# Cross attention's prologue: weight splits in four parts on two engines, and a new order of value and key projections

**Profiler page.** One profiled execution on the slowest core, in us unless ns is written; L12 is line 12 of the kernel. 1 busy time (PEld: TensorE's weight loads), 2 busy tenths in 40 slices (PEclk: granted clock), 3 DMA queues, 4 the chain that ended last, 5 costly groups with the idle time before them and its releaser, 6 DMA issues.

```text
span 365.2 us, 7533 instructions; the slowest of 8 cores (357.7 to 365.2 us)
## 1 busy us (share of the span) xinstructions
PE 333.1 (91%) x3018; PEld 234.7 (64%) x3040; DVE 237.6 (65%) x402; ACT 200.1 (55%) x309; POOL 182.0 (50%) x118
## 2 busy tenths in 40 slices
PE   8797689999999998789799989999999997997993
PEld 8474545995697577678596644554555554555982
DVE  0665565656665667856405369656989999677753
ACT  2555047767777765777144233842776866673600
POOL 6217006655555564553135900970499999765001
PEclk9899799999999999989898999999999999999999
DMA  6997512310340135996299999997999999910000
GB/s 131 345 267 163 144 48 59 93 31 17 79 96 10 30 89 99 227 236 280 73 302 319 339 326 334 375 333 235 301 328 334 341 345 337 388 58 3 3 0 29
DMA packets 17220, 68.89 MB, mean 189 GB/s; under 512 B 4684, under 2 KB 4876, under 8 KB 10786
## 3 DMA queue, kind: packets, MB, share of 16 engines
q1 hardware_dynamic: 16658, 68.13, 60.0%
q0 software_dynamic: 528, 0.28, 0.4%
HBM read 61.37 MB, written 0.26 MB: 169 GB/s over the span
## 4 chain that ended last, share of the span: by engine, by line
PE 36%; DVE 6%; POOL 4%; issue 2%; ACT 2%; DVEq 0%
PE ma_psV L244 6%; PE sa_bank L244 4%; POOL halves L216 4%; DVE halves L216 3%; PE ma_psY L53 3%; PE ma_psY L54 2%; PE ma_psY L55 2%; PE ma_quad L264 2%; PE ff_bank L244 2%; PE ma_psV L54 2%; PE ma_psV L55 2%; PE ma_psV L53 2%; PE ff_bank L53 2%; PE ff_bank L54 1%; PE ff_bank L55 1%
## 5 line engine op out<-in xcount | busy, mean ns | idle before, releaser
L634 POOL TENSOR_TENSOR xa_pT<-xa_probs,xa_pT 128x512 bf16<-128x512 f32 x55 | 64.0, 1163 | 71.8 <-ACT xa_pT L782 71.8
L216 POOL TENSOR_TENSOR halves<-raw,halves 128x2048 bf16<-128x2048 f32 x13 | 63.5, 4896 | 32.2 <-ACT halves L204 32.2
L204 ACT CAST halves<-raw 128x2048 bf16<-128x2048 f32 x25 | 47.4, 1903 | 16.6 <-PE ma_psV L55 9.5
L828 DVE TENSOR_REDUCE xa_row_max<-xa_psS 128x1 f32<-128x512 f32 x64 | 42.9, 687 | 20.4 <-PE xa_psS L660 20.4
L780 ACT ACTIVATE xa_probs<-xa_psT 128x512 f32<-128x512 f32 x64 | 38.2, 599 | 29.5 <-PE xa_psT L672 28.6
L53 PE MATMUL xa_psP<-halves,context 128*128 128x128 bf16 x256 | 46.8, 225 | 0.0
L54 PE MATMUL xa_psP<-halves,context 128*128 128x128 bf16 x256 | 46.7, 225 | 0.0
L55 PE MATMUL xa_psP<-halves,context 128*128 128x128 bf16 x256 | 46.7, 225 | 0.0
L216 POOL TENSOR_TENSOR halves<-context,halves 128x2048 bf16<-128x2048 f32 x7 | 34.1, 4891 | 22.2 <-DVE ma_pT L1298 18.0
L782 ACT ACTIVATE xa_pT<-xa_psT 128x512 bf16<-128x512 f32 x60 | 35.7, 595 | 0.0
L216 DVE TENSOR_TENSOR halves<-raw,halves 128x2048 bf16<-128x2048 f32 x12 | 32.5, 2705 | 1.6 <-ACT halves L204 1.6
(11 more groups left out here) (251 smaller groups left out, 756.6 us busy)
## 6 DMA issues: line engine op xcount, KB each, us to landing
raw<-in_stream SPq DMA_DIRECT2D x32, 1024.0 KB, 15.0
context<-in_stream SPq DMA_DIRECT2D x16, 1024.0 KB, 15.5
xa_k_lanes<-xa_k_hi SPq DMA_DIRECT2D x64, 64.0 KB, 2.0
xa_k_lanes<-in_ctx SPq DMA_DIRECT2D x4, 512.0 KB, 8.7
xa_v_parts<-in_ctx SPq DMA_DIRECT2D x4, 512.0 KB, 15.2
xa_k_lanes<-xa_k_lo SPq DMA_DIRECT2D x32, 64.0 KB, 2.0
xa_wqo<-in_xattn_wq SPq DMA_DIRECT2D x1, 1024.0 KB, 10.9
xa_wqo<-in_xattn_wo SPq DMA_DIRECT2D x1, 1024.0 KB, 8.0
```

Source lines behind the costliest of these rows:

```text
L204: (self.nc.scalar.copy(hi, raw) if by == "act" else self.nc.gpsimd.tensor_scalar(hi, raw, 1.0, None, ALU.mult)).then_inc(self.high_done, 1)
L216: engine.tensor_tensor(lo, self.raw[i % self.slots], hi, ALU.subtract).then_inc(self.low_done[by], 1)
L634: nc.gpsimd.tensor_tensor(block_of(1, k), probs[:, k, :], block_of(0, k), ALU.subtract).then_inc(s.sem_low["pool"], 1)
L828: nc.vector.tensor_reduce(row_max[:, a % 2, k:k + 1], src, AX.X, ALU.max).then_inc(s.sem_drained["S", "dve"], 1)
```

**Timings so far.**

- time, median of 3 runs: 368.63 us (366.91 to 371.64)
- profiled execution, its own time: 366.98 us
- its span on the slowest core (cores 357.7 to 365.2): 365.2 us
- TensorE matmul busy: 333.1 us (91%)
- VectorE, ScalarE, GpSimd busy: 237.6, 200.1, 182.0 us
- stage 30 to 45 us: PE busy, clock, DMA share: 10.00 of 15 us, 0.84, 0.61
- stage 45 to 60 us: PE busy, clock, DMA share: 13.18 of 15 us, 0.93, 0.18
- stage 100 to 150 us: PE busy, clock, DMA share: 48.23 of 50 us, 1.00, 0.35

**Task.**

```python
def _L0_xattn_ref(value, key, query, key_padding_mask, Wq, bq, Wk, bk, Wv, bv, Wo, bo):
    q = _split_heads(query @ Wq + bq, b)
    k = _split_heads(key @ Wk + bk, b)
    v = _split_heads(value @ Wv + bv, b)
    logits = jnp.einsum('bhqd,bhkd->bhqk', q, k) / jnp.sqrt(jnp.asarray(DEPTH, q.dtype))
    logits = jnp.where(key_padding_mask[:, None, None, :], logits, NEG_INF)
    attn = jax.nn.softmax(logits, axis=-1)
    out = jnp.einsum('bhqk,bhkd->bhqd', attn, v)
    out = out.transpose(0, 2, 1, 3).reshape(b, -1, D_MODEL)
    return out @ Wo + bo
...
x = x + _L0_xattn_ref(ctx_1024, ctx_1024, _layernorm(x, axis=-1), mask, Wq, bq, Wk, bk, Wv, bv, Wo, bo)
x = x + _L0_attn_ref(_layernorm(x, axis=-1), W_qkv, W_out)
x = x + _L0_ffn_ref(_layernorm(x, axis=-1), ...)
```

**Patch.** The key and the value weights are split in three parts each (group 0, group 1, groups 2 and 3) instead of two; the last part of each is subtracted by GpSimd. The last context block's two casts are separated, and stand in front of and behind the third key block; the third value block is projected in front of the last key block, and the fourth in front of the last two scores of head 0. Half of the query weights and the last value weights are loaded only after the second shipment of keys. The first head's first two turns (transposed scores) and exps move into the prologue, each exp waiting only for the weight splits that read its buffer.

```diff
@@ cross_order
-    yield "weight", 2, 0
+    yield "weight", 3, 0
     yield "norm", 0, 0
...
     yield from project("k", 0, 1)
     yield "context", 2, 1
     yield "queries", 0, 0
+    yield from project("v", 0, 1)
     yield "context", 3, 0
-    yield "v_half", 0, 1
-    yield "v", 0, 1
+    yield from project("k", 0, 2)
     yield "context", 3, 1
-    yield from split("v", 0, 1)
-    yield from project("k", 0, 2)
+    yield "v_half", 0, 2
+    yield "v", 0, 2
+    yield from split("v", 0, 2)
     yield from project("k", 0, 3)
     yield "weight", 1, 0
     yield "score", 0, 0
     yield "score", 0, 1
-    yield from project("v", 0, 2)
+    yield "v_half", 0, 3
+    yield "v", 0, 3
+    yield "weight", 2, 0
     yield "score", 0, 2
     yield "score", 0, 3
     yield "peak", 0, 0
-    yield from project("v", 0, 3)
-    yield "weight", 3, 0
+    yield "k_half", 1, 0
+    yield from split("v", 0, 3)
     yield "lanes", 0, 0
+    yield "weight", 4, 0
     yield "score", 1, 0
     yield "score", 1, 1
-    yield "k_half", 1, 0
+    yield "turn", 0, 0
     yield "k", 1, 0
+    yield "weight", 5, 0
     yield "score", 1, 2
+    yield "turn", 0, 1
+    yield "low", 0, 0
     yield "score", 1, 3
     yield "peak", 1, 0
     yield from split("k", 1, 0)
...
-            yield "turn", h, k
-            if h or k:
+            if h or k > 1:
+                yield "turn", h, k
+            if h or k > 1:
                 yield "low", h - (k == 0), (k - 1) % KC
@@ cross_attention
-    SPLITS = (("wk", 0, 1), ("wk", 1, G), ("wv", 0, 1), ("wv", 1, G))
+    SPLITS = (("wk", 0, 1), ("wk", 1, 2), ("wk", 2, G), ("wv", 0, 1), ("wv", 1, 2), ("wv", 2, G))
+    BY_POOL = (2, 5)
+    RAW_ENDS = {0: (0, 3), 1: (4,), 2: (1, 5)}
...
@@ sync
+            def load_queries(a):
+                cols = slice(D // 2 * a, D // 2 * (a + 1))
+                sp.dma_start(wqo[:, :, cols], t["wq"][:, :, cols]).then_inc(wq_in[a], 16)
...
-            load_weight(2)
+            load_weight(3)
...
-            sp.dma_start(wqo[:], t["wq"]).then_inc(wq_in, 16)
+            load_queries(0)
             load_context(2)
             load_context(3)
             load_weight(1)
...
                         if k == 0:
-                            load_weight(3)
+                            load_weight(2)
+                            load_weight(4)
                         else:
+                            load_weight(5)
+                            load_queries(1)
                             sp.dma_start(bv_row[:], ...)
                             sp.dma_start(bo_row[:], ...)
@@ gpsimd
+                elif kind == "weight" and a in BY_POOL:
+                    raw, hi, lo = part(a)
+                    pool.wait_ge(w_hi[a], 1)
+                    nc.gpsimd.tensor_tensor(lo, raw, hi, ALU.subtract).then_inc(w_lo[a], 1)
...
                         pool.wait_ge(*s.drained("turn", a, k))
+                        if (a, k) == (0, 0):
+                            pool.wait_ge(w_lo[2], 1)
@@ scalar
-                    if a == 0 and k == 0:
-                        for w in w_lo:
-                            act.wait_ge(w, 1)
+                    if a == 0 and k in RAW_ENDS:
+                        for i in RAW_ENDS[k]:
+                            act.wait_ge(w_lo[i], 1)
@@ vector
-                if kind == "weight":
+                if kind == "weight" and a not in BY_POOL:
```

More of the change, by code:

```diff
@@ L499, in cross_attention @@
         ctx_in, ctx_hi, ctx_lo = [sem(f"ctx_in{i}") for i in range(2 * KC)], sem("ctx_hi"), sem("ctx_lo")
-        wq_in, wo_in, norm_ready = sem("wq_in"), sem("wo_in"), sem("norm_ready")
+        wq_in, wo_in, norm_ready = [sem(f"wq_in{a}") for a in range(2)], sem("wo_in"), sem("norm_ready")
         q_hi, q_lo, q_in = sem("q_hi"), sem("q_lo"), [[sem(f"q_in{a}_{i}") for i in range(HG)] for a in range(2)]
@@ L703, in _ @@
                         pe.wait_ge(*s.drained("latents", 0, 0))
-                        pe.wait_ge(wq_in, 16)
+                    pe.wait_ge(wq_in[a], 16)
                     for gl in range(2):
@@ L711, in _ @@
                     out = psum["P"][s.bank("k", a, k)] if half else bank("k", a, k)
-                    if a < 2 and k == 0 and not half:
+                    if a < G - 1 and k == 0 and not half:
                         pe.wait_ge(w_lo[a], 1)
@@ L723, in _ @@
                     out = psum["P"][s.bank("v", a, k)] if half else bank("v", a, k)
-                    if a < 2 and k == 0 and not half:
-                        pe.wait_ge(w_lo[2 + a], 1)
+                    if a < G - 1 and k == 0 and not half:
+                        pe.wait_ge(w_lo[3 + a], 1)
                     for i in range(BLOCK // P // 2 * half, BLOCK // P // 2 * (half + 1)):
```

**Predicted.** TensorE's hold-ups bound the first 53 us; what follows, TensorE-bound and then loading, only shifts. 368.6 less 3.4 is 365.2 us, given as 365.0, range 361.8 to 368.4.

**Outcome.** Slower: a run takes 0.69% more time than it did.

The changed kernel takes 370.50 us (median of 20 runs, 368.54 to 372.13), the kernel before 368.51 us in the same comparison; the ratio is 1.0069, with a 95% interval of 1.005 to 1.0089. It is slower by 0.7%, where the forecast was 1% faster.

A forecast was written before the change was run, and what follows sets the result against it.

The forecast's parts named there:

- should only shift: Behind the prologue: what follows, TensorE-bound and then loading from the end of cross attention, only moves earlier, by about 3.4 us.
- The wait of 2.5 us for the second value block: Prologue: TensorE's 2.5 us wait for DVE to drain that block should go, as the third value block runs there.
- the fourth value block: Prologue: ends near 37.6 us instead of 47.05, saving its 5 us behind the pause for the last keys; some returns.
- the wait for row maxima: Prologue: TensorE waits 1.7 us for row maxima, the longest behind the 1.76 us value-weight split; some follow the pause.
- GpSimd's half-size split: Prologue: GpSimd's half-size weight splits estimated at 2.45 us each, the last ending near 52 us.
- The gain: Prologue: the loop over heads starts near 49.3 us instead of 52.7, about 3.4 us less.
- the first values: Loop over heads: values need the first low part near 54 us instead of 57.9; it follows at 53.3.
- it fits, but narrowly: GpSimd's last split ends near 52 us and the first low part comes at 53.3, just before values need it near 54.
- its way to 370 us: Prologue: last value weights arrive late, their cast stalls ScalarE and then GpSimd some 5 us, giving about 370; no separate chance.

The follow-up runs named there:

- the run with both edits: Changed kernel, last value weights loaded ahead of the second key shipment and first four stream loads issued at the last head's third turn: 370.13 us, ratio 1.0029.

**Why the prediction was wrong.**

- **The main cause.** The forecast let everything behind the prologue shift with it ("should only shift"), and that step failed: two losses behind the prologue took more than the prologue had gained. At the end of cross attention TensorE stood still for want of instructions, because the 16 KB block that it needed came late, through DMA queues full of data: 1.9 to 3.2 us on five cores of eight, where before three cores paused for 0.6 to 0.9 us. Behind the pause the granted clock fell to 0.62, mostly the lower level of 1.2 GHz, and on the slowest core the way from there to the next norm took 19.04 us instead of 15.33: 3.7 us, more than the 3.0 us that it had gained up to there. Then, in expert attention, the granted clock was 0.81 for 15.1 us, and this core lost another 2.6 us (125.53 instead of 122.90).
- **What shows the first loss.** TensorE stops at one and the same instruction on every paused core of a kernel, and on each of 19 such cores it ran on 2.2 to 2.7 us after the packet of an instruction block began. With the first 4 MB of the later layers' weights issued some 11 us later, the block came 3.6 to 8.4 us ahead of that instruction, no core paused, the way to the norm took 15.39 us on average instead of 17.79, and the kernel 0.9942 of the time of the kernel before (0.9907 to 0.9977), instead of 1.0069 (1.005 to 1.0089). With the value weights loaded earlier, all eight cores paused, by up to 4.6 us, and the time went to 1.0103, without a stretch at 0.81 in the profile, though with a prologue that had gained nothing.
- **What is known of the second.** It stands in the profile of the changed kernel, for 7 to 15 us on every core and 2.0 us of expert attention on average, and in none of the seven other profiles. The mean clocks of the cores say that most runs of the changed kernel had it. So the 1.3% (some 4.7 us) by which the delayed weights helped are not the pauses alone: of the 4.4 us that the two stages got shorter, 2.4 are from the stage of the pauses and 2.0 from that of the stretch, on average over the cores. Whether the change, the stream's timing or the chip of that comparison set the stretch off stays open.
- **The page that bears on it.** In the slow kernel no instruction block arrived for 11 us ahead of the pause, and the one that ended it began 0.4 us before it. The Trainium skill's page "Runtime: NRT & Kernel Launch", section "Instruction fetch mechanics", says that a sequencer fetches its instructions in 16 KiB blocks over a DMA queue of its own, the next block while it runs through the present one; the trace agrees on the size (24 blocks, 0.39 MB). It also calls the cost of a block boundary mostly hidden; here it was not, with pauses of 0.6 to 4.6 us.
- **What was right.** The wait of 2.5 us for the second value block went, the fourth value block ended at 38.17 us (forecast 37.6) instead of 47.05, and the wait for row maxima nearly went. GpSimd's half-size split took 2.12 us (estimated 2.45).
- **What was mis-sized.** The gain was put at 3.4 us, from a loop over heads that starts at 49.3 us instead of 52.7. On the slowest core its first score started at 45.96 us instead of 52.65, 6.7 us earlier. But TensorE came to the first values at 50.75 us, not near 54 as forecast, and waited 4.2 us for their low part, behind value weights that ScalarE waited 5.1 us for; the matmuls behind that wait ran at the lower clock (0.63 us each instead of 0.38). So the first head ended 1.5 us sooner on that core, and 2.3 us on average (62.74 to 60.43). The forecast held that "it fits, but narrowly", and named late value weights as its way to 370 us; that wait came as sized, but cost only part of the gain. That the time is near 370 is chance: it has the other causes above. Loading those weights earlier is no cure: ahead of the last keys they made TensorE wait up to 6.8 us for the keys, and the first head ended at 63.25 us.
- **What the change is worth without the pauses and the stretch.** With the later layers' weights delayed alike, the changed kernel took 0.9942 of the time of the kernel before and the kernel before itself 0.9973 (0.9935 to 1.0012): 0.3%, or some 1.1 us, a third of the forecast, and within the intervals.
- **Left open.** It is not shown why the pauses grew with the change. SyncE issued the first of those 4 MB 12.6 us ahead of the matmuls just before the pause, on average, before the change 11.1 us; but at 12 us four cores before paused by 0.8 us at most, and three cores after, at 12.5 to 13.3 us, not at all. With those loads out of the way, and others of later layers still in the queues, three cores paused for 0.7 to 1.5 us, so both kinds of load seem to play a part, and their shares were not separated. Of the kernel before, the comparison that gave 1.0069 has the clocks of one run only, so its other runs may have had the stretch at 0.81 too.

**What to carry to other kernels.**

A prologue that gets shorter moves what follows it against the transfers; look past the place of the change for a pause that ends with "issue", and read in the DMA view whether an instruction block landed at it. Large loads that nothing waits for yet are best handed over after the block that TensorE is about to need, but early enough for their reader: with some 11 us of delay the pauses went and the time fell by 1.3% here (a stretch at a lower clock went with them), and with some 20 us half of that was lost again. Before one cause is given for a lost time, add up all stages: here two losses of about the same size stood behind each other, and one profile alone doesn't say how many runs had both. And of two orders in one queue, neither may be free: the weights that came late for ScalarE made the keys late when they went first.

**What the runs showed of the hardware that was not expected.**

- TensorE ran on 2.2 to 2.7 us after the packet of its instruction block began, on all 19 paused cores of four profiles, and on no core of the eight profiles sooner than 2.2 us after it.
- A pause of 1.9 to 3.2 us cost up to 5 us: with it the way to the next norm took 17.5 to 20.4 us on the paused cores, without it 15.4 in the changed kernel with the delayed loads.
- In one profile of eight, TensorE's clock was granted at 0.81, neither of the two levels that all other stretches show, with TensorE busy throughout; it lasted the same 15.1 us on all four cores of one die, and 7.3 to 8.3 us on those of the other. The Trainium skill's page "TensorE: Matmul & The Clock Gate", section "Seeing it yourself", describes a peak-current limit that takes a whole die to 13/16 of the clock; 0.81 and the common length on the first die agree with that. No run here tells what set it off.
- Two loads of 256 KB that repeat one row for all partitions took 15.2 and 16.5 us to land, in the run with both edits, through queues that were 93% busy and moved only 119 GB/s.
